# The end of the layers and the whole tail in written-out engine orders

### What does this kernel compute?

```python
h = _L0_tok_ref(x, ...)                      # 4 layers: norm, softmax attention, norm, gelu MLP
h = jnp.concatenate([h, _L0_txt_ref(x_txt, p)], axis=1)
h = h + _L0_attn_ref(_layernorm(h), ...)     # below
h = h + _L0_ffn_ref(_layernorm(h), ...)      # below

# _L0_attn_ref
q = _l2norm(x @ wq); k = _l2norm(x @ wk); v = x @ wv
kv = jnp.sum(k * v, axis=-2, keepdims=True)
attn = (q * kv) @ wo + x
out = relu(attn @ w1 + b1) @ w2 + b2 + attn

# _L0_ffn_ref: E = 8 experts, K = 2
logits = x @ gate_w + gate_b
topk_vals, topk_idx = jax.lax.top_k(logits, K)   # softmax of the two gives the weights
h = relu(einsum('bsh,ehf->bsef', x, w1) + b1)
return einsum('bseh,bse->bsh', einsum('bsef,efh->bseh', h, w2) + b2, weights)
```

### What does the change do?

The layers' loop ends at step 15 on GpSimd, VectorE, ScalarE and TensorE. What steps 16 to 19 did is written out, call by call and for each engine by itself, and so is all of the tail. The functions are the same and each is called for the same items and images. Some joint pieces change their block: the output weights, the attention and the first half of the up-projection of image 0, and the turn, the norms, the Gram products and the sum over tokens of image 1 are now called in the layers' block. In the tail the order is another on each engine; the stores of image 1 come ahead of those of image 0. The diff is cut; the lists that are left out run on in the same manner.

```diff
--- before.py
+++ after.py
...
             M.fill_first()
             M.fill_stacks()
-            for s in range(STEPS):
+            for s in range(LEAVES):
...
-                if s == LEAVES:
-                    pool.wait_ge(C.tail_weights, 16 * TAIL_LOADS)
-                if LEAVES <= s < LEAVES + NORMED_EARLY:
-                    J.final_rstd(s - LEAVES)
-                joint(s, LEAVES + 3, J.joint_rstd, 2)
-                joint(s, LEAVES + 3, J.add_last_bias, 2)
-                if LEAVES <= s < LEAVES + NORMED_EARLY:
-                    J.final_affine(s - LEAVES)
...
-                joint(s, LEAVES + 3, J.joint_norm, 2)
-                joint(s, LEAVES + 3, J.key_products, 0)
...
+            maximum(14, 7)
+            mlp_residual(12)
+            leave_layers(0)
+            J.final_norm(0)
+            softmax_divided(13)
+            attention_residual(13)
+            maximum(15, 0)
+            maximum(15, 1)
+            second_norm(13)
+            values_with_bias(15)
+            for u in range(2, 6):
+                maximum(15, u)
+            maximum(15, 6)
+            maximum(15, 7)
+            mlp_residual(13)
+            J.joint_statistics(0)
+            copy_turned_weights()
+            leave_layers(1)
+            softmax_divided(14)
+            J.joint_norm(0)
+            J.final_norm(1)
+            copy_weight_products()
+            attention_residual(14)
+            second_norm(14)
+            J.square_norms(0)
+            J.joint_statistics(1)
+            J.over_key_norms(0)
+            J.joint_norm(1)
+            softmax_divided(15)
+            mlp_residual(14)
+            J.key_products(0)
+            attention_residual(15)
+            leave_layers(2)
+            second_norm(15)
+            J.final_norm(2)
+            J.square_norms(1)
+            J.over_query_norms(0)
+            J.over_key_norms(1)
+            J.joint_statistics(2)
+            mlp_residual(15)
...
+            exponential(14, 6)
+            exponential(14, 7)
+            guard(15)
+            one_over_denominators(14)
+            for u in range(0, 4):
+                exponential(15, u)
+            J.turned_rows(0)
+            exponential(15, 4)
+            exponential(15, 5)
+            exponential(15, 6)
+            exponential(15, 7)
+            second_scaled(14)
+            hidden(14)
+            one_over_denominators(15)
+            J.copy_m(0)
+            J.scale_output(0)
+            J.turned_rows(1)
+            second_scaled(15)
+            J.copy_w(0)
+            hidden(15)
+            J.turned_attention(0)
+            J.copy_m(1)
...
-                joint(s, LEAVES + 3, J.sum_over_tokens, 0)
...
+            scores_for_max(14, 7)
+            scores(13, 7)
+            mlp_down(12)
+            turn_maxima(14)
+            values(13, 1, 0)
+            values(13, 1, 1)
+            project_out(13)
+            scores(14, 0)
+            scores(14, 1)
+            scores_for_max(15, 0)
+            scores_for_max(15, 1)
+            scores(14, 2)
+            scores(14, 3)
+            project_values(15)
+            scores(14, 4)
+            scores_for_max(15, 2)
+            scores(14, 5)
+            values(14, 0, 0)
+            turn_second(13)
+            scores_for_max(15, 3)
+            scores(14, 6)
+            scores(14, 7)
+            scores_for_max(15, 4)
+            mlp_up(13)
+            scores_for_max(15, 5)
+            scores_for_max(15, 6)
+            values(14, 0, 1)
+            scores_for_max(15, 7)
+            mlp_down(13)
+            turn_joint_weights()
+            turn_maxima(15)
+            values(14, 1, 0)
+            values(14, 1, 1)
+            joint_weight_products()
+            scores(15, 0)
+            scores(15, 1)
+            project_out(14)
+            scores(15, 2)
+            scores(15, 3)
+            turn_first_image()
+            scores(15, 4)
+            scores(15, 5)
+            J.gram_products(0)
+            scores(15, 6)
+            scores(15, 7)
+            turn_second(14)
+            values(15, 0, 0)
+            values(15, 0, 1)
+            mlp_up(14)
+            values(15, 1, 0)
+            values(15, 1, 1)
+            J.sum_over_tokens(0)
+            mlp_down(14)
+            J.with_values(0)
+            project_out(15)
+            J.key_value_sums(0)
+            J.turn_rows(1)
+            turn_second(15)
+            J.gram_products(1)
+            mlp_up(15)
+            J.query_output(0)
+            J.attend(0)
+            J.turn_attention(0)
+            mlp_down(15)
+            J.sum_over_tokens(1)
+            J.mlp_up(0, 0)
+            J.mlp_up(0, 1)
...
-            for s in STEPS:
-                stage(s - 3, spread_shares)
-                stage(s - 7, store)
+            spread_shares(0)
+            spread_shares(1)
+            spread_shares(2)
+            spread_shares(3)
+            store(1)
+            store(0)
+            store(2)
+            store(3)
...
+            J.key_products(1)
+            J.final_statistics(3)
+            J.final_norm(3)
+            J.joint_norm(2)
+            J.joint_statistics(3)
+            J.joint_residual(0)
+            expert_statistics(0)
+            J.over_query_norms(1)
+            expert_norm(0)
+            J.square_norms(2)
+            top_two(0)
+            shares(0)
+            J.over_key_norms(2)
+            J.joint_residual(1)
+            expert_statistics(1)
+            J.key_products(2)
+            J.joint_norm(3)
+            low_rows(0)
+            expert_norm(1)
+            J.over_query_norms(2)
+            scale_hidden(0, 0, 0)
+            scale_hidden(0, 0, 1)
+            scale_hidden(0, 1, 0)
+            scale_hidden(0, 1, 1)
...
+            J.hidden(0, 0)
+            J.hidden(0, 1)
+            J.hidden(0, 2)
+            J.hidden(0, 3)
+            J.scale_output(1)
+            J.copy_w(1)
+            J.turned_rows(2)
+            J.turned_attention(1)
+            expert_rows(0)
+            J.hidden(1, 0)
+            J.hidden(1, 1)
+            J.hidden(1, 2)
+            J.hidden(1, 3)
+            second_over_first(0)
+            turned_shares(0)
+            J.copy_m(2)
...
-                stage(s - 4, turn_shares)
-                stage(s - 5, first_layer, 2, 1)
-                stage(s - 2, J.query_output)
-                stage(s - 6, second_layer, 7)
-                stage(s - 5, first_layer, 3, 0)
-                stage(s - 6, turn_back)
-                stage(s - 5, first_layer, 3, 1)
-                stage(s - 2, J.attend)
...
+            J.with_values(1)
+            J.mlp_up(0, 2)
+            J.mlp_up(0, 3)
+            J.key_value_sums(1)
+            J.mlp_down(0)
+            J.query_output(1)
+            J.turn_rows(2)
+            J.attend(1)
+            J.gram_products(2)
+            J.turn_attention(1)
+            turn_expert_rows(0)
+            J.mlp_up(1, 0)
+            J.mlp_up(1, 1)
+            gates(0)
+            J.mlp_up(1, 2)
+            J.mlp_up(1, 3)
+            J.mlp_down(1)
+            turn_shares(0)
+            J.sum_over_tokens(2)
+            expert_biases(0)
+            J.with_values(2)
+            J.key_value_sums(2)
+            first_layer(0, 0, 0)
+            J.turn_rows(3)
+            first_layer(0, 0, 1)
+            J.query_output(2)
+            turn_expert_rows(1)
+            J.attend(2)
+            J.gram_products(3)
+            J.turn_attention(2)
+            first_layer(0, 1, 0)
+            first_layer(0, 1, 1)
+            J.mlp_up(2, 0)
+            J.mlp_up(2, 1)
+            gates(1)
+            J.mlp_up(2, 2)
+            J.mlp_up(2, 3)
+            first_layer(0, 2, 0)
+            first_layer(0, 2, 1)
+            J.mlp_down(2)
+            J.sum_over_tokens(3)
+            first_layer(0, 3, 0)
+            first_layer(0, 3, 1)
+            J.with_values(3)
+            second_layer(0, 0)
+            first_layer(0, 4, 0)
+            first_layer(0, 4, 1)
+            J.key_value_sums(3)
+            second_layer(0, 1)
+            first_layer(0, 5, 0)
...
+            first_layer(3, 7, 1)
+            second_layer(3, 4)
+            second_layer(3, 5)
+            second_layer(3, 6)
+            second_layer(3, 7)
+            turn_back(3)
```

More of the change, by code:

```diff
@@ L656, in _ @@
                     M.turn_weights(pool, s - 2)
-                joint(s, LEAVES + 2, J.one_over_key_norms, 0)
-                joint(s, LEAVES + 2, J.add_last_bias, 1)
-                joint(s, LEAVES + 3, J.one_over_query_norms, 0)
+            pool.wait_ge(C.tail_weights, 16 * TAIL_LOADS)
+            J.final_rstd(0)
+            second_rstd(13)
+            add_mlp_bias(13)
+            J.final_affine(0)
+            J.joint_rstd(0)
+            J.final_rstd(1)
+            second_rstd(14)
+            J.final_affine(1)
+            add_mlp_bias(14)
+            J.one_over_key_norms(0)
+            J.joint_rstd(1)
```

(326 more changed lines are left out.)

49 lines of the change are left out of this document (removed).

### What does the profiler show before the change?

How to read it: one execution, slowest core, us unless ns; L and a number is a source line. 1 busy time by engine, 2 the same in 40 slices (tenths; PEclk the granted TensorE clock), 3 DMA queues, 4 the chain that set the end, 5 groups by cost and what they waited for, 6 DMA issues and landing times. The chain is left out here.

```text
span 403.9 us, 8514 instructions; the slowest of 8 cores (394.9 to 403.9 us)
## 1 busy us (share of the span) xinstructions
PE 335.8 (83%) x3007; PEld 280.4 (69%) x3007; DVE 266.0 (66%) x937; ACT 207.7 (51%) x429; POOL 113.2 (28%) x215
## 2 busy tenths in 40 slices
PE   0499958988998889888889878936688999998995
PEld 0498945766776767766668666724466879987994
DVE  7334357466777567767677766452238679999994
ACT  1135213577887578877778755614141353534341
POOL 5300021323545244453322332336234122010000
PEclk9999978699999899999999989885699899999999
DMA  3983532243233323212221110000000033030400
GB/s 63 135 140 69 142 100 58 87 125 91 77 104 94 95 66 80 84 42 50 63 63 47 48 32 3 2 0 1 0 2 0 3 111 114 2 112 2 140 16 14
DMA packets 32419, 25.00 MB, mean 62 GB/s; under 512 B 7146, under 2 KB 31059, under 8 KB 31865
## 3 DMA queue, kind: packets, MB, share of 16 engines
q1 hardware_dynamic: 31222, 23.78, 23.1%
q10 hardware_dynamic: 1155, 0.68, 0.7%
HBM read 14.01 MB, written 0.60 MB: 36 GB/s over the span
## 5 line engine op out<-in xcount | busy, mean ns | idle before, releaser
L670 DVE TENSOR_REDUCE att_negm<-bank 99x2 f32<-99x394 f32 x128 | 69.7, 565 | 22.9 <-PE bank L965 20.8
L845 ACT ACTIVATE att_E<-bank 99x396 f32<-99x396 f32 (+1 forms) x128 | 59.2, 504 | 21.8 <-PE bank L950 21.2
L950 PE MATMUL bank<-qst,kst 114*99 114x198 f32 (+1 forms) x256 | 51.8, 301 | 1.2 <-ACT att_E L845 0.8
L965 PE MATMUL bank<-kst,qst 112*99 112x198 f32 x256 | 49.6, 287 | 1.3 <-DVE att_negm L670 0.8
L950 PEld LDWEIGHTS bank<-qst,kst 114*99 114x99 f32 (+1 forms) x256 | 35.7, 181 | 11.7 <-issue 5.0
L965 PEld LDWEIGHTS bank<-kst,qst 112*99 112x99 f32 x256 | 35.0, 173 | 7.6 <-issue 4.1
L582 POOL TENSOR_TENSOR att_ve<-att_mv,eps 99x2 f32<-99x2 f32 x16 | 3.1, 195 | 97.7 <-DVE att_mv L684 97.7
L356 PE MATMUL bank<-emb_w,emb_img 112*98 112x128 f32 x128 | 25.1, 368 | 5.6 <-ACT emb_img L197 5.6
L985 PE MATMUL bank<-att_E,vblk 98*32 98x198 f32 (+1 forms) x512 | 28.8, 343 | 0.9 <-ACT att_E L845 0.9
L985 PE MATMUL bank<-att_E,oblk 98*32 98x198 f32 (+1 forms) x512 | 28.4, 340 | 0.0
L356 PEld LDWEIGHTS bank<-emb_w,emb_img 112*98 112x98 f32 x128 | 23.9, 270 | 5.7 <-issue 5.7
(11 more groups left out here) (220 smaller groups left out, 842.7 us busy)
## 6 DMA issues: line engine op xcount, KB each, us to landing
qst<-att_parts SPq DMA_DIRECT2D x96, 49.5 KB, 2.3
kst<-att_parts SPq DMA_DIRECT2D x96, 49.5 KB, 2.3
tail_spread<-weights_dram SPq DMA_DIRECT2D x4, 1096.0 KB, 5.9
emb_img<-in_x_dram SPq DMA_DIRECT2D x12, 196.0 KB, 10.8
tail_ew<-in_L_ffn_w_dram SPq DMA_DIRECT2D x16, 128.0 KB, 2.4
layers_fc<-in_L_tok_fc_w_dram SPq DMA_DIRECT2D x1, 512.0 KB
layers_fc<-in_L_tok_fc_w_dram SPq DMA_DIRECT2D x2, 256.0 KB
tail_w<-in_L_attn_w_dram SPq DMA_DIRECT2D x2, 256.0 KB
```

The source lines that it names most:

```text
L670: dve.tensor_reduce(negm[p][:, c_, g::PAIRS], src, AX.X, ALU.max, negate=True).then_inc(maxed, 1)
L845: act.activation(E[c_][0:nk, g, :, :], score_bank[u % 2][0:nk, 0:2 * NTP].rearrange("p (j t) -> p j t", j=2), ACT.Exp, scale=HD ** -0.5).t ...
L950: mm = pe.matmul(score_bank[u % 2][0:nk, j * NTP:(j + 1) * NTP], kst[q4][j][0:GUARD + 2, g, c_ * CP:c_ * CP + nk], qst[q4][0:GUARD + 2, g, :],
L965: mm = pe.matmul(max_bank[u % 2][0:CP, j * NTP:(j + 1) * NTP], qst[q4][0:GUARD, g, c_ * CP:(c_ + 1) * CP], kst[q4][j][0:GUARD, g, :], star ...
```

### How fast was the old version?

| | |
|---|---|
| time, median of 3 runs | 402.45 us (400.4 to 404.11) |
| profiled execution, its own time | 405.7 us |
| profiled execution, span of its slowest core | 403.9 us |
| spans of the 8 cores | 394.9 to 403.9 us |
| TensorE busy | 335.8 us (83%) |
| VectorE busy | 266.0 us (66%) |
| ScalarE busy | 207.7 us (51%) |
| GpSimd busy | 113.2 us (28%) |

### What was predicted before the run?

A chain of short dependent pieces with TensorE idle and slow-clocked was taken to bound the layers' end and hand-over; -6.4 - 2 - 4 + 0.5 = -11.9 us, from 402.45 to about 390.5 us, range 381 to 400 us.

### Did it help?

The kernel now needs 5.0% less time.

The kernel after takes 382.3 us (median of 4 runs, 380.65 to 383.06) against 402.36 us before; the ratio is 0.9497, with a 95% interval of 0.9443 to 0.9551. That is 20 us less, where 11.9 us were forecast; the time lies inside the range that was given, near its lower edge. Ratios are taken against runs of the kernel before on the same chip, with disturbed runs left out.

The account below looks back on a forecast made before the run.

Parts of the forecast that it names:

- a chain of short dependent pieces: Up to the layers' end and across the hand-over: TensorE busy only 6.99, 11.33 and 13.40 us of three 16 us stretches.
- about 22 us to be had: Same three stretches: 16.3 us idle, plus 18.3 us of work at 0.68 clock that would take about 12.5 us.
- I give no gain to the layers' own last chain: End of the layers' block: the last items' own pieces were counted as getting no faster, no gain in the sum.
- 6.4 + 2 us: Behind the hand-over: four pieces of images 0 and 1 (6.4 us) and smaller pieces (about 2 us) leave the path.
- 4 us of idle and slow clock: Tail, 288 to 312 us: idle and slow-clock time closed as image 0's experts start earlier, 4 us.
- 12.4 us forecast: Tail's gain before stalls: 6.4 us of four moved pieces, 2 us of smaller ones, 4 us of idle and slow clock.
- the same four pieces: Behind the hand-over before: turn 0.69, Gram products 2.88, output weights 1.92, image 1's token sum 0.93 us.
- Take off 0.5 us for new stalls: Allowance for new waits caused by the change: 0.5 us added to the time.
- image 0's experts start earlier: Tail, behind the hand-over: with moved pieces gone, image 0's experts start earlier; 4 us of idle and slow-clock time closed.
- The way to a slower time: In-order queues: a piece waiting for a late result eats the gain and costs 5 us, 407 us; slower by over 1%: 0.07.

### Why was the prediction right in its range and wrong in its reason?

The main cause of the 20 us is the order of the layers' own last pieces, and it was forecast at zero. The stretch from the output projection of item 13 to the hand-over to the tail's block, here the layers' end, fell from 51.3 to 38.6 us, and it fell to 37.3 us in a kernel that had the new order of the layers, the old tail, and none of the pieces moved between them: that kernel alone has a ratio of 0.968 to the kernel before, 3.2 of the 5.0%. That the time still fell inside the range of 381 to 400 us is in part luck: the range was wide, and with the 8.6 us that the moved pieces were worth and nothing else the time would be near 394 us (an estimate from the stretches), so the number can't tell the two reasons apart.

- That a chain of short dependent pieces bounds the end of the layers, and that idle time and a low clock of TensorE there make about 22 us to be had: right. From the output projection of item 13 to the last expert matmul 13.3 us of idle time and 7.7 us of slow-clock busy time went away.
- "I give no gain to the layers' own last chain": this step failed. It treated the holes as room for pieces from elsewhere. They were waits in the last item's chain, made by the order of the queues. Two places were tried one by one. With the gelu of item 14 and its two table loads put back between the 7th and 8th exponentials of item 15 alone, the time went from a ratio of 0.950 to 0.965, and the exponentials' stretch from 4.9 to 9.9 us (10.1 before). With image 0's token sum, value product and key-value sums put back behind the last item's MLP alone, in the kernel with nothing moved, the ratio went from 0.964 to 0.989 and the layers' end from 35.8 to 43.4 us. Behind the edit the first costs the layers' end 6.6 us and the second 7.6 us, 14.2 of the 15.5 us that the new orders gave it with nothing moved (51.3 to 35.8; an estimate, as each was put back in another kernel). The two hold the last item in different ways: the gelu with its loads takes 3.3 us of ScalarE itself, while the copy of the token sum takes 0.28 us but waits 3.97 us for TensorE, and the table load of the last item's gelu stands behind it.
- That the moved pieces leave the path behind the hand-over with 6.4 + 2 us, and that 4 us of idle and slow clock close there with them: right in mechanism and near in sum, with the shares off. With both orders new, moving the pieces takes the tail, from the hand-over to the end, from 118.2 to 106.9 us, by 11.4 of the 12.4 us forecast. Up to the first expert matmul TensorE's busy time falls by 9.8 us (28.5 to 18.8), its idle time by 2.2 us (6.2 to 4.0), and its clock rises from 0.87 to 1.00; at full clock the 28.5 us would be about 24.8 us, so some 6 us are moved work and some 6 us idle time and clock (an estimate). The 6.4 us were read from rows of which three ran at a granted clock of 0.50: the same four pieces take 3.8 us on a core of the kernel after that kept 1.00.
- "Take off 0.5 us for new stalls": too little. The move adds 2.8 us to the layers' end, so its net is 8.6 us; by the ratios, 0.964 to 0.950, it is about 1.4% or 6 us, and their intervals allow either.
- That image 0's experts start earlier: they do, but the start alone is no gain. The new order of the tail with the old layers gave a ratio of 1.005 and a tail of 116.8 us against 115.5: experts that start 5 us earlier but share TensorE with joint pieces end no earlier.
- The way to a slower time, a joint piece that holds a queue behind a late result, is real: in the kernel before, the copy of image 0's token sum did it. In the kernel after one is left: the copy of image 0's output weights (`joint_W`) stands ahead of item 15's gelu on ScalarE and waits for TensorE, 2.3 us on the four cores that kept the full clock there and 3.5 to 4.0 us on the others. No run took it away by itself; the stretch that holds it, from item 15's projection to the end of its down-projection, is 10.7 us on the first four and 12.1 to 12.3 us on the others, and 8.9 to 9.0 us (medians) in the kernels without moved pieces, which also lack the matmuls moved into it.

The queues being in order is plain in all these timelines. The Trainium skill says so too: "ScalarE/VectorE/GpSimdE queues are strict FIFO" (PSUM — Partial Sum Buffer, section Engine vs sequencer instructions), and the trace agrees: in the kernel before, the table load of the last item's gelu starts 0.02 us behind the end of the copy that had waited 3.97 us. The Trainium skill also advises to batch activations by table set rather than by function (ScalarE: Activation LUTs, section Table sets: the hidden batching unit); here the number of loads is the same in both kernels (16 of each kind, 1283 ns each), so what was won is their place, not their number.

What stays open: the 1.8 us won between the projections of items 13 and 14 (1.1 us where the clock was 1.00 in both kernels, 14.4 to 13.3) and the place of the joint weights' products between item 15's scores were not tried by themselves. The latter stands where the exponentials waited 1.3 us before on five cores, and 2.9 us on the three whose clock had fallen; with the gelu alone put back the stretch was nearly as long as before, so its own share can't be read from these runs. Nor was the old order of the tail tried once the pieces were moved out of it.

### What carries over to other kernels?

In a software pipeline's drain, write the queues out and follow the last item through them: for each of its pieces ask which piece stands in front of it in the same queue and what that one waits for. A hole on the busy engine is often not room to fill but the shadow of such a wait, and taking the wait away (14 us of the layers' end here, with no piece moved in) can be worth more than filling it (8.6 us). As advice that was not tried here: when a piece is moved forward, move it in all queues together, and only as far as its own inputs are early.

### What did the runs show of the hardware?

A short hole was followed by a slow stretch. With the gelu put back between the exponentials, TensorE idled 2.65 us, and its granted clock in the 7.3 us behind was 0.53 (0.53 to 0.57 on all eight cores), near the lower of its two levels (1.2 of 2.4 GHz); two sets of 16 matmuls took 1.22 and 1.56 us there and 0.88 and 0.86 us in the kernel after. Of the 7.7 us that the layers' end grew, 5.0 us are the later exponential, and 0.7 and 1.1 us came in the two stretches behind it, at clocks of 0.54 and 0.84 instead of 1.00 and 0.93; the remaining 1.1 us lie ahead of the edit, where five of the eight cores had a clock of 0.88 in that run. So the layers' order won twice: the waits themselves, and the clock of the work behind them.

The same hole does not always cost the same. In the kernel after all eight cores have a hole of 1.47 us on TensorE between the projection of item 15 and the turn behind it. On four of them the clock fell, in the hole or soon behind it, and the stretch from that projection to the end of item 15's down-projection took 12.1 to 12.3 us; on the other four it stayed at 1.00, and the stretch took 10.7 us.
